# DLRM tower on one core: features in runs of four samples, two tables looked up late, layers two and three laid out with samples on the partitions

## The chip, the core and the metric

The kernel runs on one core of a Trainium2 chip. The metric is the device time of one execution in microseconds (us); lower is better. The engines spoken of are TensorE (PE; its weight loads PEld), VectorE (DVE), ScalarE (ACT), GpSimd (POOL) and SyncE (SP, which here only issues DMAs).

## What is computed

512 samples have 26 categorical features and one dense row of 128 values. Each id picks a row of 128 floats from its table (11 tables have 1,000 rows, the others 1,250 to 125,000). All 351 dot products among the 27 vectors of a sample, and the dense row, go through three layers:

```python
combined = jnp.concatenate([sparse_x, dense_x[:, None, :]], axis=1)
interact = jnp.einsum('bfd,bgd->bfg', combined, combined)
z = interact[:, _TRIU_I, _TRIU_J]                  # 351 pairs
h = jnp.concatenate([z, r_dense_x], axis=1)        # 479 wide
h = jnp.maximum(h @ W_top1 + b_top1, 0.0)          # 512 wide
h = jnp.maximum(h @ W_top2 + b_top2, 0.0)          # 256 wide
y = h @ W_top3                                     # (512, 1)
```

## The kernel before, in words

The samples are four tiles of 128 (`TILES`). Every feature vector ends up, transposed, in `featT` (the 128 values of a vector on the partitions), in one of two ways.

- 15 tables are **gathered**: POOL issues one indirect DMA per table and tile (60 in all, in the order of the tiles) into `rows`. PE transposes them in groups of up to four into `ps_tp` (`transpose_group`, L269 to L276), and ACT copies a group into `featT` (`copy_group`, L449 to L453).
- 11 tables of 1,000 rows (`LOOKUP`) are **looked up** for all four tiles at once. A table is split in a high and a low part (ACT `split_hi`, DVE `split_lo`), one-hot matrices are written from the ids (six of eight chunks by two DVE instructions, `write_onehot` L526 to L536, two chunks by ACT), and 16 matmuls of 512 columns add up in one half of `ps_gram` (`lookup`, L253 to L267). ACT copies the result to `featT` (`copy_table`).

For each tile PE then makes the dot products: `gram(t, bank)` (L278 to L290) handles 64 samples, one matmul of 26 by 26 each, written to four strips of 32 partitions in turn. Both the weights and the moving operand of such a matmul are 26 single floats of a partition of `featT`. After both banks DVE transposes `ps_gram` in blocks of 32 (`transpose_gram`, L548), packs the pairs (`pack_pairs`, eight copies), PE transposes `z` into `ps_z` (`transpose_z`), DVE copies it to `zT` (`copy_zT`), and PE runs layer 1 (`layer1_dense` on the dense rows, `layer1_pairs` on the pairs). ACT applies bias and ReLU (`relu1`). `layer2` and `layer3` keep the hidden units on the partitions: 8 matmuls of 128 columns, ReLU on ACT (`relu2`), two matmuls with one weight column each, and a DVE copy of the 128 results into `y_row` on one partition (`copy_y`). One DMA stores all of `y` from there.

Every engine runs its own list in order, and semaphores tie the lists together; so what PE does next is fixed by the list in L359 to L412. `keep_busy` issues matmuls with an identity whose result nobody reads. A matmul in plain fp32 shows as two MATMUL records in the trace, so `gram` with 64 matmuls shows x128, and `layer2` with 8 shows x16; the lookups are fp32r and the transposes are of the single-record kind too.

The last tile has its own path: `transpose_gram` in two pieces, pairs packed by ACT and DVE together, `z` transposed to three different banks, then layers 1 to 3.

## Time and profile before

| | before |
|---|---|
| time, median of 3 runs | 127.53 us (127.48 to 127.82) |
| the profiled execution's own time | 127.53 us |
| its span | 125.6 us |
| mean granted TensorE clock | 0.986 |
| PE busy | 112.8 us (90%), 1510 matmul records |
| DVE busy | 63.5 us (51%) |
| ACT busy | 70.1 us (56%) |
| POOL busy | 65.0 us (52%) |

The span is what the profiler saw from the first to the last instruction; 1.93 us of the execution's time lie outside it. Positions below are microseconds from the start of the span. A busy PE is not PE at its peak, since matmuls are pipelined and the record of each goes on after the next has begun; the distance between two starts is what a matmul costs the queue.

### The profile page before, as it was taken

What the parts mean: (1) busy time and instruction counts of PE and PEld (TensorE: products, weight loads), DVE (VectorE), ACT (ScalarE), POOL (GpSimd) and SP (SyncE); (2) the same over time, 40 slices, a digit from 0 to 9 for tenths busy, and PEclk for the clock granted to TensorE, in tenths of its full rate; (3) what the DMA queues carried; (4) which work ended last, traced back from release to release, by engine and by line L of the source; (5) the groups of instructions that cost most, each with busy time, mean ns of one, the idle gap of its engine ahead of it and who ended that gap; (6) DMA issues with size and microseconds to landing.
All of it is one profiled execution on the core that took longest, in us unless ns stands there. A gap on an engine that the chain in (4) does not pass through costs nothing.

```text
span 125.6 us, 3459 instructions
## 1 busy us (share of the span) xinstructions
PE 112.8 (90%) x1510; PEld 95.8 (76%) x1510; DVE 63.5 (51%) x77; ACT 70.1 (56%) x115; POOL 65.0 (52%) x67
## 2 busy tenths in 40 slices
PE   4819998999999899999999889999998799899891
PEld 4717876787686687657998789989987797798780
DVE  1299949999999999990007710620016101003301
ACT  4298479999999999911772019214764042101131
POOL 3878877887887888887877878780000000000000
PEclk9995999999999999999999999999999999999999
DMA  1799999999999732111211212120000000000000
GB/s 38 236 285 366 262 267 265 255 262 260 234 240 236 185 102 63 43 46 44 59 51 47 63 47 65 44 61 22 5 5 5 0 0 0 5 0 5 5 0 1
DMA packets 5360, 13.13 MB, mean 104 GB/s; under 512 B 1729, under 2 KB 1985, under 8 KB 5217
## 3 DMA queue, kind: packets, MB, share of 16 engines
q1 hardware_dynamic: 3424, 8.97, 27.3%
q0 software_dynamic: 1920, 3.94, 12.5%
q8 instruction: 12, 0.20, 0.6%
q14 instruction: 4, 0.02, 0.1%
HBM read 12.90 MB, written 0.00 MB: 103 GB/s over the span
## 4 chain that ended last, share of the span: by engine, by line
PE 51%; DVE 25%; issue 14%; ACT 5%; DMA 3%; SPq 0%; ACTq 0%; DVEq 0%
PE ps_gram L288 18%; DVE onehot L532 11%; PE ps_gram L265 9%; PE ps_h L324 9%; DVE table_lo L523 7%; PE ps_h L347 4%; DVE z L557 3%; DMA ids_bc<-in_ids_lookup 3%; DVE gramT L548 2%; PE ps_tp L275 2%; PE ps_h L249 2%; PE ps_tp L347 2%; PE ps_h L319 2%; PE ps_z L297 1%; PE ps_h L355 1%
## 5 line engine op out<-in xcount | busy, mean ns | idle before, releaser
L239 POOL DMA_INDIRECT rows<-in_tbl,ids_sb x60 | 64.2, 1070 | 19.5 <-issue 18.0
L532 DVE TENSOR_TENSOR onehot<-ids_bc,ps_h 125x1536 fp32r<-125x1536 int16 x22 | 37.7, 1750 | 3.8 <-DMA ids_bc<-in_ids_lookup 3.8
L265 PE MATMUL ps_gram<-onehot,table_hi 125*128 125x512 f32 x88 | 35.9, 423 | 4.0 <-ACT table_hi L420 2.9
L265 PE MATMUL ps_gram<-onehot,table_lo 125*128 125x512 f32 x88 | 34.3, 404 | 0.3 <-DVE table_lo L523 0.3
L288 PE MATMUL ps_gram<-featT 128*26 128x26 f32 x1024 | 25.7, 288 | 1.1 <-ACT featT L453 0.6
L288 PEld LDWEIGHTS ps_gram<-featT 128*26 128x26 f32 x1024 | 24.9, 212 | 2.3 <-issue 1.2
L265 PEld LDWEIGHTS ps_gram<-onehot,table_hi 125*128 125x128 f32 x88 | 16.9, 193 | 10.8 <-DVE onehot L532 4.3
L453 ACT COPY featT<-ps_tp 128x512 f32<-128x512 f32 (+1 forms) x16 | 16.0, 997 | 8.7 <-PE ps_tp L275 8.7
L265 PEld LDWEIGHTS ps_gram<-onehot,table_lo 125*128 125x128 f32 x88 | 17.2, 196 | 4.3 <-DVE table_lo L523 1.0
L548 DVE STREAM_TRANSPOSE gramT<-ps_gram 128x832 f32<-128x832 f32 (+2 forms) x5 | 4.3, 868 | 30.1 <-PE ps_gram L288 30.1
L428 ACT ACTIVATE away<-ids_bc,vnr 125x512 f32<-125x512 int16 x22 | 14.8, 729 | 5.7 <-DMA ids_bc<-in_ids_lookup 5.7
L460 ACT ACTIVATE h1T<-ps_h,consts 128x128 f32<-128x128 f32 x16 | 7.1, 575 | 18.0 <-PE ps_h L324 18.0
L523 DVE TENSOR_TENSOR table_lo<-table_raw,table_hi 125x1024 fp32r<-125x1024 f32 x11 | 13.4, 1222 | 1.6 <-ACT table_hi L420 1.6
L324 PE MATMUL ps_h<-zT,w 127*128 127x128 f32 x96 | 11.9, 279 | 1.5 <-DVE zT L564 1.3
L324 PEld LDWEIGHTS ps_h<-zT,w 127*128 127x128 f32 x96 | 11.1, 192 | 2.3 <-DVE zT L564 1.7
L437 ACT ACTIVATE onehot<-away 125x512 fp32r<-125x512 f32 x22 | 12.8, 642 | 0.0
L420 ACT CAST table_hi<-table_raw 125x1024 fp32r<-125x1024 f32 x11 | 11.5, 1050 | 0.9 <-DMA table_raw<-in_tbl 0.9
L275 PE MATMUL ps_tp<-ident,rows 128*128 128x128 f32 x60 | 9.3, 274 | 0.4 <-DMA rows<-in_tbl,ids_sb 0.4
L442 ACT COPY featT<-ps_gram 128x512 f32<-128x512 f32 x11 | 6.5, 591 | 5.3 <-PE ps_gram L265 5.3
L275 PEld LDWEIGHTS ps_tp<-ident,rows 128*128 128x128 f32 x60 | 7.2, 140 | 2.2 <-issue 1.0
L574 DVE COPY y_row<-ps_h 1x128 f32<-1x128 f32 x3 | 1.1, 375 | 15.2 <-PE ps_h L355 15.2
L466 ACT ACTIVATE h2T<-ps_h,consts 128x128 f32<-128x128 f32 x6 | 3.5, 832 | 4.5 <-PE ps_h L347 4.5
(43 smaller groups left out, 60.1 us busy)
## 6 DMA issues: line engine op xcount, KB each, us to landing
table_raw<-in_tbl SPq DMA_DIRECT2D x11, 448.0 KB
w<-in_W SPq DMA_DIRECT2D x6, 256.0 KB, 8.8
ids_bc<-in_ids_lookup SPq DMA_DIRECT2D x1, 1152.0 KB, 10.5
rows<-in_tbl,ids_sb POOLq DMA_INDIRECT x60, 6.3
table_raw<-in_tbl SPq DMA_DIRECT2D x11, 52.0 KB
ids_bc<-in_ids_lookup SPq DMA_DIRECT2D x2, 128.0 KB, 4.6
denseT<-in_denseT SPq DMA_DIRECT2D x1, 256.0 KB, 12.2
ids_sb<-in_ids SPq DMA_DIRECT2D x1, 52.0 KB, 1.9
```

The source lines that it names most:

```text
L239: nc.gpsimd.indirect_dma_start(out=rows[:, t % ROWB, n, :], out_offset=None, in_=tables[f], in_offset=bass.IndirectOffsetOnAxis(ap=ids_sb[ ...
L265: last = nc.tensor.matmul(table_bank[k][:, :], (table_hi, table_lo)[part][:, k % 2, c, :], onehot[:, k % 2, c, :], start=n == 0, stop=n == ...
L275: last = nc.tensor.transpose(ps_tp[n % 2][:, k, :], rows[:, t % ROWB, 4 * g + k, :], ident[:, :])
L288: last = nc.tensor.matmul(ps_gram[s * S:s * S + FI, bank, k * FI:(k + 1) * FI], featT[:, t, 0:FI, p], featT[:, t, 1:F, p], start=True, sto ...
L324: last = nc.tensor.matmul(ps_h1[half][:, n, :], w1[0:ZK, c, m], zT[0:ZK, c, t % 2, :], start=False, stop=n == C1 // 2 - 1 and c == ZC - 1)
L347: last = nc.tensor.matmul(ps_h2[t][:, n, :], w2[:, c, n * P:(n + 1) * P], h1T[:, t % 2, c, :], start=c == 0 and n == 0, stop=c == C1 - 1 a ...
L420: nc.scalar.copy(table_hi[:, k % 2], table_raw[:, k % RAW]).then_inc(hi_done, 1)
L428: nc.scalar.activation(away[:, k % 2, a, :], ids_bc[0:VK, k, :], ACT.Abs, scale=-1.0, bias=vnr[0:VK, c:c + 1]).then_inc(away_done, 1)
L437: nc.scalar.activation(onehot[:, k % 2, VC - ACHUNKS[k] + a, :], away[:, k % 2, a, :], ACT.Relu, scale=-1.0, bias=1.0).then_inc(onehot_act, 1)
L453: nc.scalar.copy(featT[:, t, 4 * g:4 * g + m, :], ps_tp[n % 2][:, 0:m, :]).then_inc(group_used, 1)
L523: nc.vector.tensor_tensor(table_lo[:, k % 2], table_raw[:, k % RAW], table_hi[:, k % 2].bitcast(fp32), ALU.subtract).then_inc(lo_done, 1)
L532: nc.vector.tensor_tensor(onehot[:, k % 2, c:end, :], ids_bc[0:VK, k, :].rearrange("k (o b) -> k o b", o=1).broadcast_to(part), vnr_ps[:, ...
```

## The change

- `featT` goes from `[P, TILES, F, P]` to `[P, TILES, P // RUN, F, RUN]` with `RUN = 4`: the four values of four neighbouring samples lie together, then the next feature. The 26 floats that a matmul of `gram` reads lie 16 bytes apart, where they lay 512 bytes apart. The copies into `featT` write runs of 16 bytes.
- Of the 11 lookup tables, two (19 and 25, `k` = 9 and 10) are looked up for tiles 1 to 3 alone, with 384 columns. For tile 0 they are gathered, so tile 0 has 17 gathers in groups of 4, 4, 4, 3, 2 and the others 15; 62 in all. The last tile's groups are 4, 4, 4, 2, 1.
- `gram(0, 0)` no longer waits for these two; `lookup(9)` stands behind it, `lookup(10)` behind half of tile 0's layer 1. They write to `ps_h2_bank` and `ps_z`.
- Layer 2 has the samples on the partitions: four matmuls of 256 columns with `h1T` as weights, and layer 3 is a DVE instruction that takes the ReLU, multiplies by `W_top3` and adds up along the row (`finish`). For tiles 0 to 2 a DVE addition of the bias comes before it; for tile 3 one more matmul of PE puts the bias into the bank. `relu2` on ACT, layer 3's matmuls and `copy_y` are gone. Bias and `W_top3` come by a DMA that spreads 2 KB over 128 partitions. `y` is stored from 128 partitions, 16 bytes each.
- The first table's `split_hi` is ahead of its one-hot chunks on ACT. The 12 `keep_busy` ahead of tile 3 are 4.

```diff
+FULL = 9
+LATER_T = 1
...
+RUN = 4
+GATHER = [f for f in range(NTAB) if f not in LOOKUP] + LOOKUP[FULL:]
 NGA = len(GATHER)
-GROUPS = [GATHER[_n:_n + 4] for _n in range(0, NGA, 4)]
-NG = len(GROUPS)
-ORDER = GATHER + LOOKUP + [DENSE]
+ORDER = GATHER + LOOKUP[:FULL] + [DENSE]
 SLOT_OF = {f: n for n, f in enumerate(ORDER)}
-GROUPS_AFTER = {1: [0], 2: [1], 3: [2], 4: [3], 5: [4], 6: [5], 7: [6], 8: [7], 10: [8]}
+GROUPS = [[4, 4, 4, 3, 2], [4, 4, 4, 3], [4, 4, 4, 3], [4, 4, 4, 2, 1]]
+GROUP_AT = [(_t, _g, sum(GROUPS[_t][:_g]), _m) for _t in range(TILES) for _g, _m in enumerate(GROUPS[_t])]
+FIRST = [sum(len(_g) for _g in GROUPS[:_t]) for _t in range(TILES + 1)]
+GROUPS_AFTER = {1: [0], 2: [1], 3: [2], 4: [3, 4], 6: [5], 7: [6], 8: [7]}
+
+
+def first_tile(k):
+    return 0 if k < FULL else LATER_T
...
-        featT = sb("featT", [P, TILES, F, P])
+        featT = sb("featT", [P, TILES, P // RUN, F, RUN])
...
-        ps_h2 = [ps_h2_bank] * (TILES - 1) + [ps_tp[1]]
-        table_bank = [ps_gram[:, k % 2, :] for k in range(NL)]
+        ps_h2 = [ps_h2_bank[:, 0:N2]] * (TILES - 1) + [ps_tp[1][:, 0:2, :].rearrange("p a b -> p (a b)")]
+        later_bank = [ps_h2_bank, ps_z[:, :, :].rearrange("d c p -> d (c p)")]
+        table_bank = [ps_gram[:, k % 2, :] for k in range(FULL)] + later_bank
...
+            sp.dma_start(b1c[:, :], b1).then_inc(small_in, 16)
+            sp.dma_start(b2w3[:, :, :].rearrange("p a n -> p (a n)"), b2w3_in.broadcast_to([P, 2 * N2])).then_inc(small_in, 16)
...
-            sp.wait_ge(y_copied, TILES)
-            sp.dma_start(y.rearrange("(a b) o -> a (b o)", a=1), y_row[:, :, :].rearrange("a p t -> a (p t)")
-                         ).then_inc(y_out, 16)
+            sp.wait_ge(y_ready, TILES)
+            with nc.allow_non_contiguous_dma(reason="four results of a sample row are 16 bytes"):
+                sp.dma_start(y.rearrange("(p t) o -> p (t o)", t=TILES), y_sb[:, :]).then_inc(y_out, 16)
...
+                if 2 <= k < FULL:
                     pe.wait_ge(table_used, k - 1)
+                elif k == FULL + 1:
+                    pe.wait_ge(zT_done, 1)
+                at = first_tile(k) * P
...
-                    last = nc.tensor.matmul(table_bank[k][:, :], (table_hi, table_lo)[part][:, k % 2, c, :],
-                                            onehot[:, k % 2, c, :], start=n == 0, stop=n == 2 * VC - 1)
+                    last = nc.tensor.matmul(table_bank[k][:, at:B], (table_hi, table_lo)[part][:, k % 2, c, :],
+                                            onehot[:, k % 2, c, at:B], start=n == 0, stop=n == 2 * VC - 1)
...
-                        last = nc.tensor.matmul(ps_gram[s * S:s * S + FI, bank, k * FI:(k + 1) * FI], featT[:, t, 0:FI, p],
-                                                featT[:, t, 1:F, p], start=True, stop=True, tile_position=(0, s * S))
+                        last = nc.tensor.matmul(ps_gram[s * S:s * S + FI, bank, k * FI:(k + 1) * FI], featT[:, t, p // RUN, 0:FI, p % RUN],
+                                                featT[:, t, p // RUN, 1:F, p % RUN], start=True, stop=True, tile_position=(0, s * S))
...
+                if t == 1:
+                    pe.wait_ge(table_used, NL)
...
-                    pe.wait_ge(table_done, NL)
+                    if half == 1:
+                        pe.wait_ge(table_done, NL)
...
+                    pe.wait_ge(table_used, FULL + 1)
+                elif t < TILES - 1:
+                    pe.wait_ge(y_ready, t)
+                else:
+                    pe.wait_ge(group_used, FIRST[TILES])
+                    nc.tensor.matmul(ps_h2[t], ident[:, :], b2w3[:, 0, :], start=True, stop=False)
+                for c in range(C1):
                     pe.wait_ge(h1_relu, C1 * t + c + 1)
-                    for n in range(C2):
-                        last = nc.tensor.matmul(ps_h2[t][:, n, :], w2[:, c, n * P:(n + 1) * P], h1T[:, t % 2, c, :],
-                                                start=c == 0 and n == 0, stop=c == C1 - 1 and n == C2 - 1)
-                if chunks[-1] == C1 - 1:
-                    last.then_inc(h2_done, 1)
-
-            def layer3(t):
-                pe.wait_ge(h2_relu, C2 * (t + 1))
-                for c in range(C2):
-                    last = nc.tensor.matmul(ps_h2[t][0:1, C2, :], w3[:, c:c + 1], h2T[:, t % 2, c, :],
-                                            start=c == 0, stop=c == C2 - 1)
-                last.then_inc(y_done, 1)
+                    last = nc.tensor.matmul(ps_h2[t], h1T[:, t % 2, c, :], w2[:, c, :],
+                                            start=c == 0 and t < TILES - 1, stop=c == C1 - 1)
+                last.then_inc(h2_done, 1)
...
-            keep_busy(12, ps_h2_bank)
-            transpose_group(3 * NG + 3)
+            pe.wait_ge(y_ready, TILES - 1)
+            keep_busy(4, h2_thirds)
+            transpose_group(FIRST[3] + 4)
...
+                nc.scalar.copy(featT[:, t:TILES, :, SLOT_OF[LOOKUP[k]], :].rearrange("d t p r -> d (t p) r"),
+                               table_bank[k][:, t * P:B].rearrange("d (p r) -> d p r", r=RUN)).then_inc(table_used, 1)
...
+                nc.scalar.copy(featT[:, t, :, at:at + m, :].rearrange("d p f r -> d f p r"),
+                               ps_tp[n % 2][:, 0:m, :].rearrange("d f (p r) -> d f p r", r=RUN)).then_inc(group_used, 1)
...
             write_away(0)
+            split_hi(0)
             write_onehot(0)
-            split_hi(0)
             write_away(1)
...
+            def finish(t):
+                dve.wait_ge(h2_done, t + 1)
+                if t == 0:
+                    dve.wait_ge(small_in, 32)
+                src = ps_h2[t]
+                if t < TILES - 1:
+                    if t >= 1:
+                        dve.wait_ge(y_ready, t)
+                    nc.vector.tensor_tensor(h2b[:, :], ps_h2[t], b2w3[:, 0, :], ALU.add).then_inc(h2_biased, 1)
+                    dve.wait_ge(h2_biased, t + 1)
+                    src = h2b[:, :]
+                nc.vector.scalar_tensor_tensor(h2w[:, :], src, 0.0, b2w3[:, 1, :], op0=ALU.max, op1=ALU.mult,
+                                               accum_out=y_sb[:, t:t + 1]).then_inc(y_ready, 1)
...
-            for k in range(1, NL):
+            for k in range(1, FULL + 1):
                 table(k)
-            for t in range(2):
-                transpose_gram(t)
-                pack_pairs(t)
-                copy_zT(t)
-            copy_y(0)
-            copy_y(1)
...
+            finish(1)
...
```

The lists of PE and DVE move as follows. The rows are instructions in the order of the engine's list, of the kernel before and of the changed one (line, operation, what it writes and reads, shape and count; a plain fp32 matmul counts once here).

PE before, from the last transposes of the lookups to layer 1 of tile 0:

```order
L275 MATMUL ps_tp<-ident,rows 128x128 x4
L288 MATMUL ps_gram<-featT 26x26 x64
L275 MATMUL ps_tp<-ident,rows 128x128 x4
L288 MATMUL ps_gram<-featT 26x26 x64
L319 MATMUL ps_h<-denseT,w 128x128 x4
L288 MATMUL ps_gram<-featT 26x26 x64
L297 MATMUL ps_z<-ident,z 127x128 x3
L324 MATMUL ps_h<-zT,w 128x128 x12
```

PE changed, from the transposes behind `lookup(8)` to `lookup(10)`, whose first two matmuls close the piece:

```order
L292 MATMUL ps_tp<-ident,rows 128x128 x4
L305 MATMUL ps_gram<-featT 26x26 x64
...
L292 MATMUL ps_tp<-ident,rows 128x128 x3
L305 MATMUL ps_gram<-featT 26x26 x64
L339 MATMUL ps_h<-denseT,w 128x128 x2
L292 MATMUL ps_tp<-ident,rows 128x128 x4
L316 MATMUL ps_z<-ident,z 127x128 x3
L344 MATMUL ps_h<-zT,w 128x128 x6
L292 MATMUL ps_tp<-ident,rows 128x128 x4
L282 MATMUL ps_z<-onehot,table_hi 128x384
L282 MATMUL ps_z<-onehot,table_lo 128x384
```

The "..." stands for the 16 matmuls of `lookup(9)`. Tile 1's first `gram` half stood between tile 0's second half and the transposes of its `z`; now it comes after all of tile 0's layer 1.

DVE before, the end of the lookups and the start of tile 0:

```order
L523 TENSOR_TENSOR table_lo<-table_raw,table_hi 125x1024
L532 TENSOR_TENSOR onehot<-ids_bc,ps_h 125x1536
L548 STREAM_TRANSPOSE gramT<-ps_gram 128x832
```

DVE changed, the same place and on to table 10 and the first `finish`:

```order
L555 TENSOR_TENSOR onehot<-ids_bc,ps_h 125x3x384
L571 STREAM_TRANSPOSE gramT<-ps_gram 128x832
...
L587 COPY zT<-ps_z 127x3x128
L555 TENSOR_TENSOR onehot<-ids_bc,ps_h 125x3x384
L545 TENSOR_TENSOR table_lo<-table_raw,table_hi 125x1024
L555 TENSOR_TENSOR onehot<-ids_bc,ps_h 125x3x384
L603 TENSOR_TENSOR h2b<-ps_h,b2w 128x256
L606 SCALAR_TENSOR_TENSOR h2w,y_sb<-h2b,b2w 128x256
```

Table 10's three DVE instructions moved from ahead of tile 0's block transpose to behind its copy of `zT`.

PE before, between the pairs of tile 2 and the dot products of tile 3:

```order
L324 MATMUL ps_h<-zT,w 128x128 x12
L347 MATMUL ps_h<-h1T,w 128x128 x8
L275 MATMUL ps_tp<-ident,rows 128x128 x4
L355 MATMUL ps_h<-h2T,consts 1x128 x2
L319 MATMUL ps_h<-denseT,w 128x128 x4
L249 MATMUL ps_h<-ident_r 128x384 x12
L275 MATMUL ps_tp<-ident,rows 128x128 x3
L288 MATMUL ps_gram<-featT 26x26 x128
```

PE changed, the same place:

```order
L344 MATMUL ps_h<-zT,w 128x128 x12
L292 MATMUL ps_tp<-ident,rows 128x128 x2
L369 MATMUL ps_h<-w,h1T 128x256 x4
L339 MATMUL ps_h<-denseT,w 128x128 x4
L263 MATMUL ps_h<-ident_r 128x384 x4
L292 MATMUL ps_tp<-ident,rows 128x128
L305 MATMUL ps_gram<-featT 26x26 x128
```

Layer 3 is gone from PE's list, eight of the twelve fillers too, and one row is transposed last instead of three.

## Rows read from the trace of the kernel before

**Rows 1.** The page: PE and its clock in 40 slices, and the chain by engine.

```profile
PE   4819998999999899999999889999998799899891
PEclk9995999999999999999999999999999999999999
...
PE 51%; DVE 25%; issue 14%; ACT 5%; DMA 3%; SPq 0%; ACTq 0%; DVEq 0%
```

**Rows 2.** Timeline of DVE: start us, length us, line, operation, operands, idle before.

```profile
17.78 1.22 DVE L523 TENSOR_TENSOR table_lo<-table_raw,table_hi 125x1024 fp32r<-125x1024 f32 x1 [1.57 <-ACT table_hi L420]
...
45.70 3.42 DVE L532 TENSOR_TENSOR onehot<-ids_bc,ps_h 125x1536 fp32r<-125x1536 int16 x2
...
54.63 1.75 DVE L532 TENSOR_TENSOR onehot<-ids_bc,ps_h 125x1536 fp32r<-125x1536 int16 x1
...
67.92 3.41 DVE L557 COPY z<-gramT 128x9 f32<-128x9 f32 x8
```

**Rows 3.** Timeline of ACT: table 2 arriving, group copies of two rounds, one beside a gram.

```profile
16.70 1.05 ACT L420 CAST table_hi<-table_raw 125x1024 fp32r<-125x1024 f32 x1 [0.92 <-DMA table_raw<-in_tbl]
...
26.52 0.59 ACT L453 COPY featT<-ps_tp 128x512 f32<-128x512 f32 x1
...
30.68 0.61 ACT L453 COPY featT<-ps_tp 128x512 f32<-128x512 f32 x1
...
63.58 3.04 ACT L453 COPY featT<-ps_tp 128x512 f32<-128x512 f32 x1 [1.50 <-PE ps_tp L275]
```

**Rows 4.** Timeline of PE: first half of tile 0's dot products, the transposes after it.

```profile
59.74 3.22 PE L288 MATMUL ps_gram<-featT 128*26 128x26 f32 x128 [0.28 <-issue]
62.89 0.66 PE L275 MATMUL ps_tp<-ident,rows 128*128 128x128 f32 x4
```

**Rows 5.** Timeline of PE: tile 1, from a group's transposes to the pairs.

```profile
80.58 0.60 PE L275 MATMUL ps_tp<-ident,rows 128*128 128x128 f32 x4
81.02 0.50 PE L297 MATMUL ps_z<-ident,z 128*127 128x128 f32 x3
81.35 1.06 PE L319 MATMUL ps_h<-denseT,w 128*128 128x128 f32 x8
82.33 0.60 PE L355 MATMUL ps_h<-h2T,consts 128*1 128x128 f32 x4
82.86 2.94 PE L324 MATMUL ps_h<-zT,w 127*128 127x128 f32 x24
```

**Rows 6.** Timeline of PE: tile 2 after its dot products, and tile 3's.

```profile
95.17 1.16 PE L319 MATMUL ps_h<-denseT,w 128*128 128x128 f32 x8
...
98.59 2.94 PE L324 MATMUL ps_h<-zT,w 127*128 127x128 f32 x24 [0.65 <-DVE zT L564]
101.38 1.95 PE L347 MATMUL ps_h<-h1T,w 128*128 128x128 f32 x16
...
105.48 2.35 PE L249 MATMUL ps_h<-ident_r 128*128 128x384 f32 x12
107.68 0.49 PE L275 MATMUL ps_tp<-ident,rows 128*128 128x128 f32 x3
108.73 6.25 PE L288 MATMUL ps_gram<-featT 128*26 128x26 f32 x256 [0.57 <-ACT featT L453]
```

**Rows 7.** Timeline of PE and of DVE: the end of tile 3.

```profile
120.31 2.05 PE L347 MATMUL ps_tp<-h1T,w 128*128 128x128 f32 x16
123.08 0.60 PE L355 MATMUL ps_tp<-h2T,consts 128*1 128x128 f32 x4 [0.72 <-ACT h2T L466]
...
123.71 0.37 DVE L574 COPY y_row<-ps_tp 1x128 f32<-1x128 f32 x1 [4.87 <-PE ps_tp L355]
```

**Rows 8.** Waits: who waited for whom, us in total, times, longest us.

```profile
PEld ps_gram L265 <- DVE onehot L532: 4.3, 8, 0.7
```

**Rows 9.** DMA: landing of the 60 gathers, and of the ids.

```profile
DMA to landing us min/median/max: 2.5/6.3/8.2
...
ids_sb<-in_ids SPq DMA_DIRECT2D x1, 52.0 KB, 1.9
```

More of the change, by code:

```diff
@@ L70, in pair_rows, with build @@
     return out
-def build(nc, denseT_in, ids, ids_lookup, tables, W1, W2, small, y):
+def build(nc, denseT_in, ids, ids_lookup, tables, W1, W2, b1, b2w3_in, y):
     fp32 = mybir.dt.float32
@@ L361, in _ @@
             pe.wait_ge(ident_ready, 1)
-            for k in range(NL):
+            for k in range(FULL):
                 lookup(k)
@@ L584, in _ @@
             split_lo(0)
-            for k in range(1, NL):
+            for k in range(1, FULL + 1):
                 table(k)
-            for t in range(2):
-                transpose_gram(t)
-                pack_pairs(t)
-                copy_zT(t)
-            copy_y(0)
-            copy_y(1)
+            transpose_gram(0)
+            pack_pairs(0)
+            copy_zT(0)
+            table(FULL + 1)
+            finish(0)
+            transpose_gram(1)
+            pack_pairs(1)
+            copy_zT(1)
+            finish(1)
             transpose_gram(2)
@@ L595, in _ @@
             copy_zT(2)
-            copy_y(2)
+            finish(2)
             transpose_gram(TILES - 1, 0, JHALF)
@@ L602, in _ @@
             copy_last_zT(2)
-            copy_y(TILES - 1)
-_INS = ["denseT", "ids", "ids_lookup"] + [f"tbl_{i}" for i in range(NTAB)] + ["W1", "W2", "small"]
+            finish(TILES - 1)
+_INS = ["denseT", "ids", "ids_lookup"] + [f"tbl_{i}" for i in range(NTAB)] + ["W1", "W2", "b1", "b2w3"]
 def kernel(**inputs):
```

191 lines of the change are left out of this document (96 added, 95 removed).

## The prediction

> **What bounds the kernel now.** I read the page first, then the timelines engine by engine. PE is at 9 tenths nearly everywhere, and half of the chain that ended last lies on it, a quarter on DVE [rows 1]. The timelines part this into two stages. Up to 59 us DVE sets the pace: from table 2 on it works without a hole, and the second one-hot part of table 8 starts at 45.70, that of table 10 at 54.63, so a table takes 4.46 us [rows 2]. PE waits for these parts eight times, 4.3 us in all [rows 8], so it needs less for one. ACT does too: two group copies a round apart start at 26.52 and 30.68, 4.16 us [rows 3]. From 59.74 on PE sets the pace; its list runs from one group to the next [rows 4 to 6], with holes only where it waits for a tile's transposed pairs and for the last copy ahead of tile 3. So a saving counts if it shortens DVE's work before the first `gram`, or PE's list after it, and a new hole in PE's list counts in full.
>
> **The start.** With `split_hi(0)` first on ACT, PE can begin up to 1 us earlier. But ACT's part of table 2 waits until 16.70 for its DMA and DVE takes over at 17.78 [rows 2, 3]; DVE's chain hangs on that. Gain: 0. (At most 1 us, if that DMA came earlier; nothing in the change moves it.) Two groups stand behind `lookup(4)`, the second with the 16th and 17th gather. Landing takes up to 8.2 us [rows 9], which could hold PE 1 to 2 us there, but PE has about 0.5 us to spare in each later round (4.3 over 8 [rows 8]), so four rounds take it up. Cost: 0.
>
> **The first gram comes two tables earlier.** DVE's last part for table 8 is at 45.70, for table 10 at 54.63 [rows 2]: 8.93 us between them. `gram(0, 0)` started at 59.74 [rows 4] and starts at 50.8, behind the same copy of ACT.
>
> **The rest of PE's list, walked.** Distances between starts: half a gram 3.15 (59.74 to 62.89) [rows 4]; four transposes 0.44, three for z 0.33, layer 1's dense part 0.98, layer 3 0.53 [rows 5]; pairs 2.8 (98.59 to 101.38) [rows 6]; layer 2 1.8 (1.95 less the overlapping tail) [rows 6]. Two things have no row.
> A lookup matmul of 384 columns: the fillers have 384 too, twelve in 2.35 us, less the last one's tail of 0.35, over eleven steps: 0.18 each [rows 6]. Sixteen are 2.9 us.
> A layer 2 record of 256 columns: layer 3's records have 128 columns and a single weight column and still stand 0.11 apart (0.60 less 0.27, over three steps) [rows 7], so the streamed columns set the price, and 256 cost 0.22. Four matmuls are 8 records, 1.8 us: layer 2 stays as it was. The other bound is 0.12 a record, 0.9 us less for each tile, if the weights were the price.
>
> - From 50.8: gram 3.15, `lookup(9)` 2.9 (its one-hots were ready at about 51.1, since DVE's 1152 elements need 1.26 where 1536 need 1.67, 3.42 less 1.75 [rows 2], and the low part 1.14, 1.22 less the same overlap of 0.08), three transposes 0.33, gram 3.15: tile 0's dot products end at 60.35.
> - In tile 2 the pairs start 3.42 us after the list has left the gram (95.17 to 98.59) [rows 6]: block transpose, packing, transposes of z, copy. PE now has only 0.9 us of work beside that and z's transposes 0.33, so here is a **new hole of about 2 us**, where before the first half of tile 1's gram stood. Pairs start at 63.8, half of them take 1.4, a group 0.4: 65.6.
> - DVE turns to table 10 only after the copy of zT, at 63.7: 1.26 + 1.14 + 1.26, the last part ready at 67.45. `lookup(10)` does its first six matmuls and waits; then ten at 0.18 and the drain 0.35: 69.55. PE loses about 1 us. Half the dense part and half the pairs, 1.9: 71.45.
> - gram 3.15, layer 2 1.8, group 0.4, dense 1.0, gram 3.15: tile 1's dot products end at 80.95. Again 3.42 to the pairs, with 0.75 to 1.1 us of other work and so a hole of 2.3: 84.4. Pairs 2.8, gram 3.15, layer 2 1.8, group 0.45, gram 3.15: 95.75. Again 3.42: 99.15; here the dense part fills 1 us.
> - Pairs 2.8, two transposes 0.25, layer 2 1.8: 104.0. DVE's two instructions on 256 columns need about 0.45 each (128 columns from PSUM took 0.37 [rows 7], 1024 took 1.22 [rows 2]), and layer 1's dense part hides most of that: fillers start at 105.15. Four of them 0.73; one row's transpose and copy 0.65 (three rows took 1.05 from 107.68 to 108.73 [rows 6]). Tile 3's gram starts at 106.5, before at 108.73 [rows 6]: **2.2 us earlier**.
>
> So the 2.2 us are what is left of tile 0's share of two tables, three layer 3s (1.6 us) and eight fillers (1.4 us) after the holes of tiles 0 and 1 have taken their part.
>
> **The end.** From gram to layer 2 nothing changes: 108.73 to 120.31 becomes 106.5 to 118.1 [rows 6, 7]. The bias matmul adds two records, 0.45. Layer 2 then ends at 120.35, its result stands at 120.5. One DVE instruction of 0.45 replaces ReLU, layer 3 and copy, which ended at 124.08 [rows 7]: 121.0, **3.1 us earlier in all**. The store took 1.5 us to the end of the span (125.6). Now it writes 128 pieces of 16 bytes. The nearest row is the load of the ids, 128 pieces too, 1.9 us [rows 9]. I take 2.0, bounds 1.5 and 2.6. Span 123.0, with the 1.93 us outside it **124.9 us**. The profiled execution took as long as the median, so the sum needs no correction.
> The Trainium skill (DMA: Bandwidth & Descriptors, Specifications) says that pieces under 512 bytes are read, changed and written back; by that the store would sit at its upper bound, and the forecast at 125.5. No row here shows a store of small pieces.
>
> **Reads and writes of featT.** While a gram runs, others crawl: ACT's group copy takes 3.04 us in place of 0.59 [rows 3], DVE's packing 3.41 at 67.92, until that gram ends [rows 2]. A stride of 16 in place of 512 bytes may lift that. In the changed order it is worth nearly nothing: packing no longer stands beside a gram, and ACT's ReLUs of layer 1 that do were ready in time. `finish(1)` is beside one; crawling it could cost 0.1 to 0.3 us.
> Could gram itself change its pace? A record takes 3.15 / 128 = 0.0246 us. Streamed columns at layer 3's price (0.11 for 128) make 0.022 for 26, so it is nearly all streaming, and I take no change; I keep 10% either way, 2.5 us over the eight halves.
> The Trainium skill (SBUF — State Buffer, Who interferes with whom) says that PE and ACT never wait on anyone. By it the layout could change nothing, and this rival would have no chance; but the 3.04 us of ACT speak against the rule, so it keeps some.
>
> **Rivals.**
> 1. *The clock falls in a new hole.* It stood at 5 tenths (1.2 of 2.4 GHz) in one slice before, 9.4 to 12.6 us, and in the slice ahead of it PE was busy for 1 tenth of 3.1 us [rows 1]. The new holes are about 2 us, with short work inside, so against it speaks that they are shorter. If one brings such a slice at half clock, it costs half of 3.1: +1.6, **126.5**.
> 2. *The copies into featT become ACT's burden (slower).* Writing in runs of 16 bytes may be slower than 512-byte runs, and no row has such a write on ACT. ACT has 0.3 us to spare per table [rows 2, 3], 0.15 per copy. Beyond that ACT sets the pace for some seven tables. At twice the time (0.59 to 1.2 us, two copies a table) a round is 5.4 us: 7 x 0.9 = 6.4, **131.3**. It becomes slower than now when a copy takes over 0.9 us.
> 3. *gram's pace changes with the stride.* 10% faster **122.4**, 10% slower **127.4**.
> 4. *Layer 2's price is the weights.* Four times 0.9: **121.3**.
>
> **The numbers.** Forecast 124.9: 0.55. Rival 1: 0.15. Rival 2: 0.08. Rival 3: 0.06 faster, 0.06 slower. Rival 4: 0.05. Left over 0.05, half of it above. Without rivals 2 and 4 and the faster half of 3 (0.19) the range is 123.0 to 127.4: above it ends at the slower half of 3; below it is the forecast less 0.5 for the store and 1.4 for the three holes, were they a third shorter than I walked them. A measurement of this kernel can tell about 0.3% (0.4 us) from no change. Faster by over that: the forecast, rivals 1 and 4 and the faster half of 3, 0.83 with a little of the rest. Within: 0.07 (the slower half of 3). Slower: 0.10 (rival 2 and the rest).
>
> **What would show it.** DVE's last full part still at 45.7 and gram at 50.8; 3.4 us from gram to pairs in tiles 0 to 2; `lookup(10)` waiting for DVE's last part; layer 2 records 0.22 apart; tile 3's gram at 106.5; one DVE instruction at the end and 2.0 us after it. A granted clock below 1.00 after 14 us means rival 1; group copies above 0.74 us away from any gram, rival 2; halves of gram off 3.15, rival 3. The forecast is wrong if DVE no longer sets the pace before 47 us, or if the holes are filled or longer.

## The result and the profile after

| | before | changed |
|---|---|---|
| time, median of 12 runs each | 127.85 us | 118.1 us |
| ratio, 95% interval | | 0.924 (0.921 to 0.928) |
| profiled execution: time, span | 127.53, 125.6 us | 117.65, 115.9 us |
| PE busy | 112.8 us | 100.2 us |

The change takes 9.7 us off, where 2.6 were forecast, and the time lies below the range. The ratios here and below compare fast executions of the two kernels alone, while the medians take in every execution. The page of the changed kernel, with the same lines as [rows 1]:

```profile
PE   4909999999979999999968999984999699877891
PEclk9999999999999999999996799999999999999999
...
PE 58%; DVE 19%; issue 13%; DMA 5%; ACT 2%; SPq 1%; DVEq 0%
```

The DVE and PE timelines of the changed kernel, for the end of the lookups and tile 0 (they answer to [rows 2], [rows 4] and, for what happens between gram and pairs, [rows 6]):

```profile
45.60 3.02 DVE L555 TENSOR_TENSOR onehot<-ids_bc,ps_h 125x1536 fp32r<-125x1536 int16 x2
63.62 1.35 DVE L555 TENSOR_TENSOR onehot<-ids_bc,ps_h 125x1152 fp32r<-125x1152 int16 x1
```

```profile
50.70 1.98 PE L305 MATMUL ps_gram<-featT 128*26 128x26 f32 x128 [0.28 <-issue]
52.61 0.44 PE L282 MATMUL ps_h<-onehot,table_hi 125*128 125x384 f32 x1
...
55.49 0.49 PE L292 MATMUL ps_tp<-ident,rows 128*128 128x128 f32 x3
55.91 2.14 PE L305 MATMUL ps_gram<-featT 128*26 128x26 f32 x128
57.98 0.71 PE L339 MATMUL ps_h<-denseT,w 128*128 128x128 f32 x4
...
60.11 0.60 PE L316 MATMUL ps_z<-ident,z 128*127 128x128 f32 x3 [0.98 <-DVE z L580]
61.36 2.42 PE L344 MATMUL ps_h<-zT,w 127*128 127x128 f32 x12 [0.65 <-DVE zT L587]
...
67.97 0.68 PE L339 MATMUL ps_h<-denseT,w 128*128 128x128 f32 x4
```

Up to the first gram the walk holds to 0.1 us (DVE 45.60 for 45.70, gram 50.70 for 50.8). `lookup(9)` takes 2.88 us (52.61 to 55.49; 2.9 forecast). The first miss is the half gram: 1.91 us to the next start and 2.07 for the second (55.91 to 57.98), for 3.15. From the end of gram to the pairs 3.38 us pass (57.98 to 61.36), as forecast, with holes of 0.98 and 0.65. Then the twelve records of pairs last 2.42 us and 2.21 to the next start; at full clock they take 1.4 (the second twelve, 68.49 to 69.92 in the same trace, and experiment 5). The stretch of 62 to 63 us shows the clock at its lower level, 1.2 of 2.4 GHz (length, busy of five engines, granted clock, DMA share, GB/s):

```profile
62.00:63.00 1.00, 1.00 (x7) 1.00 (x6) 1.00 (x2) 0.00 (x0) 0.89 (x1) 0.50 0.27 66
```

Later tiles, and ACT beside a gram (which answers to [rows 3], where this copy took 3.04 us):

```profile
71.98 1.99 PE L369 MATMUL ps_h<-w,h1T 128*128 128x256 f32 x8
...
77.27 0.55 PE L292 MATMUL ps_tp<-ident,rows 128*128 128x128 f32 x3
79.64 0.60 PE L316 MATMUL ps_z<-ident,z 128*127 128x128 f32 x3 [1.82 <-DVE z L580]
...
80.89 2.94 PE L344 MATMUL ps_h<-zT,w 127*128 127x128 f32 x24 [0.21 <-DVE zT L587]
...
100.69 2.85 PE L305 MATMUL ps_gram<-featT 128*26 128x26 f32 x196 [0.35 <-ACT featT L475]
105.08 1.02 PE L305 MATMUL ps_gram<-featT 128*26 128x26 f32 x60 [1.53 <-issue]
106.03 1.31 PE L263 MATMUL ps_h<-ident_r 128*128 128x384 f32 x6
```

```profile
50.50 0.59 ACT L475 COPY featT<-ps_tp 128x512 f32<-128x512 f32 x1
```

Two things are new. Tile 3's gram, 256 records, is cut at record 196 by a hole of 1.53 us in which PE waits for nothing that the trace shows. And ACT's group copy from 50.50 to 51.09, of which all but the first 0.2 us stands beside the gram that starts at 50.70, takes its usual 0.59 us.

The end, by DVE's timeline (it answers to [rows 7]):

```profile
113.57 0.42 DVE L606 SCALAR_TENSOR_TENSOR h2w<-ps_tp,b2w 128x256 f32<-128x256 f32 x1 [3.65 <-PE ps_tp L369]
113.92 0.08 DVE L606 DVE_READ_ACCUMULATOR h2w<-ps_tp,b2w 128x1 f32 x1
```

The last result stands at 114.0, and 1.9 us later the span ends.

**Where the difference to the forecast went.** Forecast for tile 3's gram: 106.5. It starts at 100.69, 5.8 us earlier: six halves at some 1.1 us are 6.5, and the slow clock at tile 0 took back about 0.8 (2.21 us for the first twelve records of pairs in place of 1.43). Then gram itself takes 5.34 us with its hole in place of 6.18, and some 0.5 us come from small steps behind it and the store. That is 7.1 us, the difference of the spans (123.0 and 115.9).

### The profile page after: what moved, and what is told of

Its sections match the earlier page's. It is cut to its first block, busy times and chain, and to the rows that moved or that the text cites. A ratio compares the mean times of both kernels' runs of the same rounds, so it can differ in the third digit from the quotient of the medians.

```text
span 115.9 us, 3363 instructions
## 1 busy us (share of the span) xinstructions
PE 100.2 (87%) x1458; PEld 85.1 (73%) x1458; DVE 61.1 (53%) x84; ACT 56.8 (49%) x109; POOL 66.2 (57%) x69
## 4 chain that ended last, share of the span: by engine, by line
PE 58%; DVE 19%; issue 13%; DMA 5%; ACT 2%; SPq 1%; DVEq 0%
PE ps_gram L282 14%; PE ps_gram L305 14%; PE ps_h L344 11%; DVE onehot L555 6%; DVE table_lo L545 5%; PE ps_h L369 5%; DMA table_raw<-in_tbl 5%; DVE gramT L571 3%; PE ps_tp L292 3%; PE ps_z L282 3%; PE ps_h L282 3%; DVE z L580 2%; PE ps_z L316 2%; PE ps_tp L369 2%; DVE zT L587 1%
## 5 line engine op out<-in xcount | busy, mean ns | idle before, releaser
L555 DVE TENSOR_TENSOR onehot<-ids_bc,ps_h 125x1536 fp32r<-125x1536 int16 (+1 forms) x22 | 36.2, 1677 | 4.3 <-DMA ids_bc<-in_ids_lookup 3.8
L282 PE MATMUL ps_gram<-onehot,table_hi 125*128 125x512 f32 x72 | 29.9, 435 | 3.1 <-ACT table_hi L439 2.7
L282 PE MATMUL ps_gram<-onehot,table_lo 125*128 125x512 f32 x72 | 28.0, 407 | 0.0
L475 ACT COPY featT<-ps_tp 128x512 f32<-128x512 f32 (+3 forms) x18 | 9.5, 535 | 22.9 <-PE ps_tp L292 22.9
L305 PE MATMUL ps_gram<-featT 128*26 128x26 f32 x1024 | 16.2, 222 | 2.2 <-issue 1.8
L305 PEld LDWEIGHTS ps_gram<-featT 128*26 128x26 f32 x1024 | 15.2, 148 | 3.7 <-issue 2.5
L448 ACT ACTIVATE away<-ids_bc,vnr 125x512 f32<-125x512 int16 (+1 forms) x22 | 14.3, 708 | 4.8 <-DMA ids_bc<-in_ids_lookup 4.8
L458 ACT ACTIVATE onehot<-away 125x512 fp32r<-125x512 f32 (+1 forms) x22 | 12.4, 621 | 0.0
L483 ACT ACTIVATE h1T<-ps_h,b1c 128x128 f32<-128x128 f32 x16 | 4.9, 366 | 12.5 <-PE ps_h L344 12.5
L369 PE MATMUL ps_h<-w,h1T 128*128 128x256 f32 x24 | 5.9, 388 | 0.0
```

What stands on the lines that cost most here:

```text
L282: last = nc.tensor.matmul(table_bank[k][:, at:B], (table_hi, table_lo)[part][:, k % 2, c, :], onehot[:, k % 2, c, at:B], start=n == 0, sto ...
L305: last = nc.tensor.matmul(ps_gram[s * S:s * S + FI, bank, k * FI:(k + 1) * FI], featT[:, t, p // RUN, 0:FI, p % RUN], featT[:, t, p // RUN ...
L369: last = nc.tensor.matmul(ps_h2[t], h1T[:, t % 2, c, :], w2[:, c, :], start=c == 0 and t < TILES - 1, stop=c == C1 - 1)
L448: nc.scalar.activation(away[:, k % 2, a, at:B], ids_bc[0:VK, k, at:B], ACT.Abs, scale=-1.0, bias=vnr[0:VK, c:c + 1]).then_inc(away_done, 1)
L458: nc.scalar.activation(onehot[:, k % 2, VC - ACHUNKS[k] + a, at:B], away[:, k % 2, a, at:B], ACT.Relu, scale=-1.0, bias=1.0).then_inc(oneh ...
L475: nc.scalar.copy(featT[:, t, :, at:at + m, :].rearrange("d p f r -> d f p r"), ps_tp[n % 2][:, 0:m, :].rearrange("d f (p r) -> d f p r", r ...
```

## The experiments

**1. The stride, undone and alone.** In the changed kernel the layout is one number:

```diff
-RUN = 4
+RUN = 128
```

> The changed kernel with RUN = 128: the features of a sample lie 512 bytes apart again, all else stays changed. Theory S (the stride of gram's reads is what set its pace): half a gram goes back from 2.05 us to 3.15, eight halves cost 8 x 1.1 = 8.8 us less the 1.5 us hole inside tile 3's gram, which would close, and less about 0.8 if the clock no longer falls: 118.1 + 6.5 to 8.8 = 124.6 to 127 us; the group copies of ACT beside a gram take about 3 us again. Rival O (order and neighbours: the pace came from what else runs beside gram, or from where the halves stand): half a gram stays near 2.05 us and the time within 0.5 us of 118.1.

Measured: 127.41 us, ratio to before 0.997 (0.992 to 1.001). PE and ACT in its trace:

```profile
51.72 3.22 PE L305 MATMUL ps_gram<-featT 128*26 128x26 f32 x128 [0.28 <-issue]
...
107.79 4.84 PE L305 MATMUL ps_gram<-featT 128*26 128x26 f32 x196 [0.36 <-ACT featT L475]
...
112.84 1.60 PE L305 MATMUL ps_gram<-featT 128*26 128x26 f32 x60 [0.21 <-issue]
```

```profile
51.52 3.37 ACT L475 COPY featT<-ps_tp 128x512 f32<-128x512 f32 x1
```

Half a gram takes 3.15 us again (the next start at 54.9 is that of `lookup(9)`), ACT's copy beside it 3.37 us, and the hole in tile 3's gram shrinks to 0.21 us. Theory S holds, and the stride is worth 9.3 us in this order by the medians (7.2% by the ratios); 127.41 us is 0.4 above the upper end of what was expected. The ten executions lie between 125.99 and 128.39 us, and the traced one, the shortest of them, is 8.3 us above that of the changed kernel. The run also says that everything else together is worth 0.4 us or nothing (the interval of the ratio takes in 1), which is taken up in experiment 5.

The other way round, the kernel before with the new layout alone:

```diff
-        featT = sb("featT", [P, TILES, F, P])
+        featT = sb("featT", [P, TILES, P // RUN, F, RUN])
...
-featT[:, t, 0:FI, p],
+featT[:, t, p // RUN, 0:FI, p % RUN],
```

(and the moving operand and ACT's copies in the same way).

> The kernel before with the new layout of featT alone (RUN = 4), in the order of before. Theory S: half a gram takes 2.05 us, 8 x 1.1 = 8.8 us less, of which tile 3's gram may give back 1.5 in a hole as in the changed kernel, and some comes back where DVE's packing was hidden under a gram of 3.2 us: 119 to 122 us. Rival O: half a gram 3.15 us, 127.5 us.

Measured: 124.82 us, ratio 0.976 (0.970 to 0.981). That is 3.0 us less than before, outside the 119 to 122 us of theory S and below the 127.5 of rival O. PE's timeline shows why:

```profile
59.65 2.13 PE L289 MATMUL ps_gram<-featT 128*26 128x26 f32 x128 [0.28 <-issue]
...
62.30 1.93 PE L289 MATMUL ps_gram<-featT 128*26 128x26 f32 x115
64.79 0.40 PE L289 MATMUL ps_gram<-featT 128*26 128x26 f32 x13 [0.56 <-issue]
...
66.43 1.79 PE L289 MATMUL ps_gram<-featT 128*26 128x26 f32 x105
70.02 0.52 PE L289 MATMUL ps_gram<-featT 128*26 128x26 f32 x23 [1.80 <-issue]
...
105.66 2.32 PE L289 MATMUL ps_gram<-featT 128*26 128x26 f32 x155 [0.57 <-ACT featT L455]
109.12 1.59 PE L289 MATMUL ps_gram<-featT 128*26 128x26 f32 x101 [1.14 <-issue]
```

gram itself is as fast as in the changed kernel, but the halves are broken by holes without a releaser: 0.56 and 1.80 us here, 0.40 and 0.91 in tile 2, 1.14 in tile 3, 4.8 us in all. What ends them is taken up in experiment 3. DVE's packing beside tile 0's gram, 3.41 us before [rows 2], takes

```profile
66.32 0.89 DVE L560 COPY z<-gramT 128x9 f32<-128x9 f32 x8
```

so the layout frees the neighbours of gram too.

**2. How wide a stride, and whose.** The changed kernel with other values of `RUN`, one execution each.

> The changed kernel with RUN = 1: the 26 floats that gram reads are next to each other, and the copies into featT write single floats 108 bytes apart. If any short stride serves, half a gram takes 2.05 us as with 16 bytes. If several reads of one 16-byte line are faster still, less than 2.0. If single-float writes cost ACT (rival 2 of the prediction, stronger than with runs of four), its group copy is above 0.74 us and the lookups run slower than 4.46 us each; if not, it is 0.59 us.

> The changed kernel with RUN = 32: features 128 bytes apart. If the cost grows with the stride, half a gram lies between 2.05 and 3.15 us, near 2.6. If it is a threshold near the 16-byte line, 3.15 as with 512. If only strides like 512 clash, 2.05.

> The changed kernel with RUN = 8: features 32 bytes apart. RUN = 32 (128 bytes) took 3.2 us for half a gram like 512 bytes, RUN = 4 (16 bytes) 2.05, RUN = 1 (4 bytes) 1.75 to 1.8. If reads of neighbouring 16-byte pieces are what is fast, 32 bytes costs clearly more than 2.05, some 2.6 to 3.2 us. If only strides of 128 bytes and up clash, 2.05.

> The changed kernel with RUN = 16, features 64 bytes apart. Half a gram took 2.05 us at 16 bytes, 2.08 to 2.2 at 32 and 3.2 at 128 and 512. If the clash starts with 128 bytes, 2.1 us; if it starts with 64, 3.2; if it grows, about 2.6.

The second half of tile 0's gram, in the order RUN = 1, 8, 16, 32, by PE's timeline of each kernel:

```profile
64.03 1.80 PE L305 MATMUL ps_gram<-featT 128*26 128x26 f32 x128
```

```profile
56.22 2.17 PE L305 MATMUL ps_gram<-featT 128*26 128x26 f32 x128
```

```profile
56.09 2.35 PE L305 MATMUL ps_gram<-featT 128*26 128x26 f32 x128
```

```profile
57.51 3.28 PE L305 MATMUL ps_gram<-featT 128*26 128x26 f32 x128
```

| bytes between features | half a gram, us | time of the kernel, us |
|---|---|---|
| 4 | 1.80 | 122.97 |
| 16 | 2.14 | 118.1 |
| 32 | 2.17 | 118.75 |
| 64 | 2.35 | 119.61 |
| 128 | 3.28 | 128.1 |
| 512 | 3.21 | 127.4 |

(lengths of the rows, each with a tail of about 0.07 beyond the next start.) Between 16 and 32 bytes the stride costs almost nothing, at 64 a little, and at 128 the whole 1.1 us; the step lies between 64 and 128. So it is neither the single 16-byte piece nor a steady growth: of the two answers named for RUN = 8, that of 2.6 to 3.2 is out, and for RUN = 32 the growth to 2.6 is. At 4 bytes the second half shown is not the quickest: both halves of tile 2 take 1.27 us there (91.18 and 94.73), so 1.80 us is not gram's floor, and why the earlier halves need more was not followed. At 128 bytes, where gram is as slow as at 512, ACT's group copy beside it (50.83) takes 1.80 us and not 3.37, so the neighbours suffer less while gram suffers all of it.

At 4 bytes gram is fastest and the kernel 4.9 us slower (one execution, against the median of the changed kernel). That is rival 2 of the prediction, in another layout; ACT's timeline of that kernel has a group copy of the lookup stage:

```profile
29.34 1.36 ACT L475 COPY featT<-ps_tp 128x512 f32<-128x512 f32 x1
```

1.36 us, where runs of 16 bytes take 0.59. With single floats ACT sets the pace of the lookups (DVE waits 0.6 to 1.0 us for ACT's high part in nearly every round), and the first gram starts at 57.76 for 50.70. Runs of four are short enough for gram and long enough for ACT.

Then one operand of gram alone got the wide stride, from a constant tensor, with featT otherwise as in the changed kernel:

```diff
-featT[:, t, p // RUN, 0:FI, p % RUN],
+still[:, 0:FI, p],
```

> The changed kernel, but the weights of every gram matmul are read from a tensor filled once by DVE (still), whose 26 floats lie 512 bytes apart; the moving operand stays in featT, 16 bytes apart. The dot products are left out by this (they are made with a constant), all instructions stay. If the weights' reads set gram's pace, half a gram is 3.15 us; if the moving reads do, 2.05; if each adds its part, between.

> The mirror image: the moving operand of every gram matmul is read from the constant tensor with its floats 512 bytes apart, the weights from featT 16 bytes apart; the dot products are left out as well. If the moving reads set the pace, 3.15 us for half a gram; if the weights' do, 2.05.

> The changed kernel with RUN = 128, the weights of gram read from the constant tensor: both operands now lie 512 bytes apart, but in two tensors (the dot products are left out). With one of the two at 512 bytes half a gram took 2.25 us, with both in featT 3.15. If it needs only both streams with a wide stride, 3.15 here too, and ACT's group copy beside a gram takes some 3 us. If the two streams clashed because they read the same tensor a fixed distance apart, clearly less, 2.3 to 2.5.

PE's timeline of the three (weights wide; moving operand wide; both wide, in two tensors), the same half as above:

```profile
57.25 2.30 PE L308 MATMUL ps_gram<-featT,still 128*26 128x26 f32 x128
```

```profile
56.69 2.28 PE L308 MATMUL ps_gram<-still,featT 128*26 128x26 f32 x128
```

```profile
57.00 2.23 PE L308 MATMUL ps_gram<-featT,still 128*26 128x26 f32 x128
```

2.30, 2.28 and 2.23 us. Neither stream alone makes gram slow, and neither do both, as long as they read two tensors; all 3.2 us appear only where weights and moving operand come from `featT` with 128 bytes or more between their floats. ACT's copies beside these grams took 0.66, 0.63 and 0.65 us. So it takes both streams of a matmul in `featT` at a wide stride, and then ACT and DVE beside it are slow as well. That the two streams clash in the memory is the reading that fits; what in the addresses makes them do so (the distance of one feature between the two reads, or where the second tensor lies) was not tried further and stays open. The times were 118.97, 120.5 and 118.81 us.

**3. The holes without a releaser.**

```diff
             gram(t, 0)
+            keep_busy(8, h2_thirds)
             gram(t, 1)
```

> The changed kernel with eight fillers (1.44 us of PE) between the two halves of tile 3's gram. In the changed kernel PE stands still for 1.53 us at record 196 of these 256, waiting for nothing that the trace shows; with 512-byte strides the same place had 0.21 us, with 4-byte strides 2.07. Theory I (PE runs through its instructions faster than they are delivered): the fillers are 16 instructions only, so PE spends its time while instructions arrive, the hole goes and the time stays at 118.1 within 0.3. Rival (a stall of fixed length, or one that does not depend on how fast PE gets there): the fillers add 1.4 us, 119.5.

Measured: 118.16 us, against 118.1 without these eight. The PE timeline:

```profile
102.50 1.90 PE L305 MATMUL ps_gram<-featT 128*26 128x26 f32 x128 [0.35 <-ACT featT L476]
104.33 1.69 PE L263 MATMUL ps_h<-ident_r 128*128 128x384 f32 x8
105.94 1.91 PE L305 MATMUL ps_gram<-featT 128*26 128x26 f32 x128
107.78 1.33 PE L263 MATMUL ps_h<-ident_r 128*128 128x384 f32 x6
```

1.6 us of fillers cost nothing, and both halves run in one piece: the end of gram is 5.3 us behind its start with the fillers (102.50 to 107.78) as without (100.69 to 106.03). So the hole is no stall of fixed length.

The hole also stands at a fixed count of PE's instructions. In the kernels that have the changed kernel's list it is always at record 196 of 256. With 22 fillers more ahead of it (experiment 5) it comes 22 records earlier. In the kernel before with the layout it stands at record 155, and where layers 2 and 3 lost 36 records ahead of it (experiment 4) at 191, 36 later. The first line is of the kernel with the fillers, the second of the one of experiment 4; 82 and 65 records are what is left of the 256:

```profile
105.89 1.34 PE L305 MATMUL ps_gram<-featT 128*26 128x26 f32 x82 [1.45 <-issue]
...
108.95 1.08 PE L290 MATMUL ps_gram<-featT 128*26 128x26 f32 x65 [1.47 <-issue]
```

The trace also shows the instructions arrive. The page has a DMA queue for them, q8, with 11 packets of 16 KB. One of them starts between 102.3 and 102.5 us in the changed kernel (packets, MB, share of 16 engines in this stretch of 0.2 us):

```profile
q8 instruction: 1, 0.02, 42.1%
```

The share makes 1.35 us, so it has landed by 103.7, and PE goes on at 105.08, some 1.4 us later. So it is with every such hole: 19 of 0.16 to 2.07 us in twelve traces, inside gram and once in a dense part, and each ends 1.27 to 1.58 us after a packet of q8 has landed. In tile 3 of the changed list that moment is 3.9 to 4.6 us behind the start of gram wherever half a gram takes less than 2.4 us, whether PE had taken 1.86 us for the records ahead of the hole (4 bytes) or 3.52 (64 bytes); the holes are 2.07 and 0.57 us. A faster gram only waits longer there. With 128 and 512 bytes it is 5.1 us, of which gram needs 4.9 and 4.8. So theory I holds: a half gram is 256 instructions (128 weight loads and 128 matmul records), and PE runs through them in 2 us, faster than they come. Which engine a packet is for the trace does not name, and why one starts when it does stays open.

**4. What the order is worth.** Layers 2 and 3 alone on the kernel before, and the same with the layout; the late tables and the new order are missing in both.

> The kernel before with the change of layers 2 and 3 alone (256-column layer 2, finish on DVE, bias matmul in tile 3, the spread load and the store from 128 partitions). By the prediction's terms: three layer 3s of 0.53 off PE's list, at the end ReLU, layer 3 and copy (1.7 us) against the bias matmul (0.45) and one DVE instruction (0.45), the store 0.4 longer: 1.6 + 0.8 - 0.4 = 2.0 us less, 125.9 to 126.2. Rival: layer 2's matmuls or the spread load cost what this saves: 127.8.

> The kernel before with both the layout (RUN = 4) and the change of layers 2 and 3, but all eleven tables looked up for all tiles ahead of the first gram, and PE's order as before. If the late tables and the new order are worth something only because they keep the gram halves apart (theory I: PE runs ahead of its instructions where halves follow each other closely), this kernel has holes of about 5 us in all inside gram, as the kernel with the layout alone had (4.8), and takes 125.0 - 3.3 = 121.7 us, 3.6 above the changed kernel. Rival: the order is worth nothing, 118 to 119 us.

Measured: 125.02 us, ratio 0.982 (0.976 to 0.989), and 122.07 us, ratio 0.944 (0.927 to 0.961). The ratio makes the first 2.3 us (1.4 to 3.1), so the price of 2.0 lies within what was measured. Its last DVE instruction begins at 119.81, with the result at 120.25, where the copy of before ended at 124.08 [rows 7]. Tile 3's gram starts there already at

```profile
106.05 6.25 PE L289 MATMUL ps_gram<-featT 128*26 128x26 f32 x256 [0.57 <-ACT featT L444]
```

as against 108.73 [rows 6], and that with all twelve fillers. These 2.7 us are more than the 1.6 priced for three layer 3s; the traced execution (123.90 us) is also 3.6 us below that of before, and the surplus was not followed. The second kernel's execution again had holes inside gram: 0.37 and 1.80 us in tile 0 and 1, 1.47 in tile 3. By the ratios it is 2.6 us slower than the changed kernel (by the medians 4.0, near the 3.6 expected), and its holes are 2.1 us longer (3.6 against 1.5; about 5 in all were expected). The holes need not be the whole difference: in its trace the granted clock fell to 0.50 twice behind the first gram, between 72 and 78 and between 110 and 114 us, and in the changed kernel's once.

Ratios to the kernel before, all kernels together:

| | wide stride | short stride |
|---|---|---|
| order of before | 1 | 0.976 |
| order of before, new layers 2 and 3 | 0.982 | 0.944 |
| changed order, late tables, new layers 2 and 3 | 0.997 | 0.924 |

At the wide stride the late tables with the new order lose 1.4% (1.8 us; the intervals don't meet), at the short stride they gain 2.0% (2.6 us; the intervals, 0.927 to 0.961 and 0.921 to 0.928, just meet). In these runs they pay only together with the layout, and that gain is not beyond doubt.

**5. The clock.** Fillers in the three holes:

```diff
             transpose_group(FIRST[2])
+            keep_busy(5)
             transpose_z(0)
+            pe.wait_ge(table_used, FULL + 1)
+            keep_busy(3, h2_thirds)
```

(and 9 in tile 1, 5 in tile 2).

> The changed kernel with fillers in its three new holes (5 and 3 matmuls with the identity in tile 0, 9 in tile 1, 5 in tile 2, each 0.18 us, all shorter than the hole they stand in). Theory C (the clock falls because of the holes): no fall after 16 us, the pairs of tile 0 take 1.4 us and not 2.2; 0.8 us less than 118.1 in runs like the profiled one, 117.3 us, and a narrower spread of the times. Rival: the clock falls for another reason, or the fillers push the path: 118.1 or up to 0.5 above.

> The changed kernel with RUN = 128 (512-byte strides) and the fillers of a_warm in the three holes. The prediction priced everything but gram's pace; with gram at its old pace this kernel should give the forecast of 124.9 us if the clock does not fall, and a_run128 (127.4) lies above that by what falls of the clock cost. Theory C: 125.0 to 125.8 us. Rival (one of the other terms was wrong too, and the clock is not what lies between 124.9 and 127.4): 127 us or more.

Measured: 117.6 us (118.1 without), ratio to before 0.920 (0.915 to 0.926), and at the wide stride 125.31 us (127.41 without), ratio 0.981 (0.977 to 0.984). In the second the clock is whole, and the pairs of tile 0 are at full pace:

```profile
PEclk9999999999999999999999999999999999999999
```

```profile
64.46 1.60 PE L344 MATMUL ps_h<-zT,w 127*128 127x128 f32 x12
...
107.54 6.21 PE L305 MATMUL ps_gram<-featT 128*26 128x26 f32 x256 [0.35 <-ACT featT L483]
```

So the walk of the prediction, with gram at its old pace, comes to 125.3 where 124.9 was worked out. At the wide stride the fillers are worth 2.1 us by the medians and 2.0 by the ratios, whose intervals don't meet. With them the late tables and the new order are worth about nothing there (0.981 against 0.982), where they lost 1.4% without.

That the clock is what the fillers save is shown in a trace only at the short stride. With them the granted clock is 1.00 from 16 us on, the first twelve records of pairs take 1.44 us (63.36 to 64.80) in place of 2.21, and from the first gram to the last result 62.4 us pass (52.70 to 115.1) for 63.3 (50.70 to 114.0). This execution took 118.79 us all the same, because its first gram came 2.0 us later. The edit is worth 0.5 us by the medians; the two intervals overlap, so this gain alone is not certain. At the wide stride the traced execution without fillers, 125.99 us, has its clock at 0.50 only from 9 to 15 us and at 1.00 behind the first gram, and is as fast from there to the last result as the one with fillers (70.6 and 70.3 us). The other nine executions, 126.63 to 128.39 us, have no trace. Their mean granted clock is 0.946 to 0.973, that of the traced one 0.973, and with fillers it is 0.986 to 1.000; that fits a fall in the holes and does not show one.

**6. A version that beats both.** The hole in tile 3's gram can take work, and the list ahead of it need not wait.

```diff
             layer2(2)
-            dense(3)
-            pe.wait_ge(y_ready, TILES - 1)
-            keep_busy(4, h2_thirds)
             transpose_group(FIRST[3] + 4)
             t = TILES - 1
             gram(t, 0)
+            dense(3)
             gram(t, 1)
+            pe.wait_ge(y_ready, TILES - 1)
             keep_busy(6, h2_thirds)
```

> The changed kernel; ahead of tile 3's gram neither four fillers nor the wait for DVE's finish of tile 2, and layer 1's dense part of tile 3 stands between the two halves of gram instead of ahead of them. Tile 3's gram starts right after layer 2 and the last copy, 1.9 us earlier (98.1 + 0.65 = 98.8 for 100.7). By theory I the 1 us of the dense part falls into the hole of 1.53, so tile 3's gram ends about 1.5 to 1.9 us earlier: 116.3 us. If instructions arrive at a set time whatever stands ahead, all but the fillers' place is lost: the hole grows and 117.5 to 118.1 results. If the four fillers were needed to keep the clock at 1.00, gram and pairs of tile 3 slow down: above 118.1.

> The edits of a_warm and a_end together. If they are independent, the sum of both gains: 115.5 us. If the fillers' instructions (22 matmuls, 44 instructions) make the hole in tile 3 longer, up to 0.5 above that.

Measured: 115.88 us, ratio to before 0.904 (0.900 to 0.909), and with the fillers of experiment 5 too 115.79 us, ratio 0.905 (0.901 to 0.909). Of the latter the timeline of PE, tile 3:

```profile
99.23 1.91 PE L305 MATMUL ps_gram<-featT 128*26 128x26 f32 x128 [0.35 <-ACT featT L482]
101.07 1.16 PE L339 MATMUL ps_h<-denseT,w 128*128 128x128 f32 x8
102.16 2.21 PE L305 MATMUL ps_gram<-featT 128*26 128x26 f32 x128
104.30 1.31 PE L263 MATMUL ps_h<-ident_r 128*128 128x384 f32 x6
```

No hole is left, and the dense part costs nothing on the path: gram ends 5.1 us behind its start for 5.3. The four fillers ahead of tile 3 were not needed. Against the changed kernel it is 2.3 us less. The two gains do not add up clearly: 115.79 for 115.5 expected, and within the intervals the same as the first edit alone.

## Why the prediction was wrong

The direction was right, the size was not, and one term did it.

- **The start, and the first gram two tables earlier:** as worked out (45.60, 50.70). PE waited 0.79 us for the 17th gather at 33.25 and had made it good by the first gram.
- **Lookups of 384 columns, layer 2 with 256:** 0.18 us a matmul and 1.83 us a layer (71.98 to 73.81), as worked out. Rival 4 falls.
- **gram's pace:** the step that failed. "A record takes 3.15 / 128 = 0.0246 us. Streamed columns at layer 3's price (0.11 for 128) make 0.022 for 26, so it is nearly all streaming, and I take no change". A record takes 0.016 us at 16 bytes and 0.0135 or less at 4 bytes, so 26 columns do not need 0.022 us, and 0.0246 was the price of the wide stride: the price of 128 columns in matmuls over the whole array does not carry over to four strips worked in turn. (That the strips overlap is argued; the runs show only the pace.) The margin of 10% for rival 3 came from the same argument and was too small; the true change was 35%. Experiments 1 and 2 show the stride as its cause.
- **The sign that was misread:** ACT at 3.04 for 0.59 and DVE's packing at 3.41 beside a gram [rows 2, 3]. The prediction asked what ACT and DVE lose by it, and for gram it trusted the price of streaming. With the short stride all three became fast (0.59, 0.89 and 2.05 us for half a gram), and gram, on PE's list, was the one whose loss counted.
- **The Trainium skill** (SBUF — State Buffer, Who interferes with whom) has PE and ACT never waiting on anyone. The traces disagree on both: ACT 3.37 against 0.59 us, a half gram 3.15 against 2.05, with `RUN` as the only edit. The prediction took the ACT rows as evidence against the rule and still let the rule's conclusion stand for gram.
- **The holes ahead of the pairs:** 3.38, 3.62 and 3.38 us for 3.42, as worked out.
- **`lookup(10)`:** 5.75 us were worked out from the start of the pairs ahead of it to its end, about 1 us of them a wait for DVE. With gram at its old pace (experiment 1) the same stretch took 5.82 us (64.73 to 70.55), with two waits of PE's weight loads for DVE of 0.4 us each. In the changed kernel there was no such wait: DVE's last part was ready at 64.97, and PE, late by the slow clock, took it up after that; the stretch took 6.61 us (61.36 to 67.97).
- **Rival 1, the clock:** it happened. The granted clock stood at 0.50 from 62 to 65 us of the profiled execution, behind the hole in tile 0, and cost about 0.8 us there (1.6 was the price). Without gram's change the median was 127.4 us, at the edge of the range, and 125.3 with the holes filled; that the clock made this difference is likely, not shown (experiment 5).
- **Rival 2:** fell for runs of 16 bytes (0.59 us a copy), and stands for single floats (1.36 us).
- **Layers 2 and 3:** 2.3 us alone (1.4 to 3.1) for 2.0.
- **The store:** 1.9 us for 2.0. The Trainium skill's rule on pieces under 512 bytes (DMA: Bandwidth & Descriptors, Specifications) would have put it, by the prediction's reading, at the upper bound of 2.6. The trace shows 0.4 us more than the store from one partition took; whether the pieces were read and written back it does not show.

What came with the gain stands nowhere in the prediction: a faster gram runs out of instructions. It took 1.5 us back here, and the same holes come to 4.8 us in the order of before.

## What to carry to other kernels

When a strided stream and its neighbours are slow at the same time, change the stride first, and try several: here 16 to 32 bytes served reader and writer, 4 was best for the reader and slowed the writer, and 128 cost the reader all of the gain. Do not take the price of a small matmul from large ones; what bounds it is shown by varying it. And a list of short matmuls can outrun its instructions, as here with 256 of them in 2 us: look for holes that no semaphore ends and for the packets of the instruction queue ahead of them, and put long matmuls (a dense layer, a lookup) between the parts of such a list rather than in front.
